# The maximum of the next input over partitions: two small products and a row maximum in place of a GpSimd all-reduce

## The edit

`reduce_u` is no longer called for sequences 1 to 8; sequence 0 keeps it. For the others TensorE turns the column `umax` into a row by a product with the identity (`turn_max`, "m1" in the tail), VectorE takes the maximum of that row (`row_max`), and TensorE spreads the one number over 128 partitions by a product with a row of ones (`spread_max`, "m2"). Both products write the PSUM bank `ps_yo`, and `scale_u` reads it there, so the first `new_state` of a stage waits for `scale_u`. `measure_u` moves ahead of the last output tile in VectorE's tail, and two decoding units move behind that tile, with `row_max` between them. The load, the measuring and the reduction for a ninth sequence, which does not exist, go. The projection piece Z0 moves from slot 22 to slot 23.

```diff
-HEAD = ["a0", "e0", "Z4", "a1", "e1", "Z5", "e2"]
+HEAD = ["a0", "e0", "Z4", "m1", "a1", "e1", "Z5", "e2", "m2"]
-TAIL = {"pro": ["x7", "Z5", "Z2", "a0", "Z3", "e0", "a1", "e1", "e2"], ...
+TAIL = {"pro": ["x7", "Z5", "Z2", "a0", "Z3", "e0", "a1", "m1", "e1", "e2", "m2"], ...
-BODY_USES = [... (22, "Z0"), (24, "Z1"), ...
+BODY_USES = [... (23, "Z0"), (24, "Z1"), ...
...
# SyncE
-                sp.wait_ge(u_max, nb + 1)
+                sp.wait_ge(u_max, nb)
-                    if n == 8 and st.proj is not None:
+                    if n == 8 and b + 2 < nb:
                         load_u(b + 2, True)
# TensorE
+            def turn_max(b):
+                pe.wait_ge(u_max, b + 1)
+                need(pe, q3_free, b - 1)
+                mm(ps_yo[0:1, 0:P], umax[:, :], ident[:, :], start=True, stop=True).then_inc(u_turned, 1)
+
+            def spread_max(b):
+                pe.wait_ge(u_row, b)
+                mm(ps_yo[:, 0:1], ones_row[:, :], umax_row[:, :], start=True, stop=True).then_inc(u_all, 1)
...
                 if c == 0:                      # new_state
                     need(pe, q3_free, b)
+                    if b + 1 < nb:
+                        pe.wait_ge(u_scale, (b + 1) * 5 + 1)
# VectorE
+            def row_max(b):
+                dve.wait_ge(u_turned, b)
+                v.tensor_reduce(umax_row[:, :], ps_yo[0:1, 0:P], AX.X, ALU.max).then_inc(u_row, 1)
...
-                ch.step(v.tensor_scalar(utmp[:, 0:1], umax_all[:, :], 1e-30, None, ALU.max))
+                most = umax_all[:, :] if b == 0 else ps_yo[:, 0:1]
+                ch.step(v.tensor_scalar(utmp[:, 0:1], most, 1e-30, None, ALU.max))
...
+                if b + 2 < nb:
+                    measure_u(b + 2)
+                use_in(st, SLOTS, "o")
+                norm_tile_end(st, TT - 1)
                 for k in DECODE_LATE[st.kind]:
                     for part in range(4):
                         decode(b, k, part)
-                use_in(st, SLOTS, "o")
-                norm_tile_end(st, TT - 1)
-                if st.proj is not None:
-                    measure_u(b + 2)
+                    if k == 2 and b + 2 < nb:
+                        row_max(b + 2)
...
+            row_max(1)                           # VectorE, ahead of the first body
             body(Stage("body", 0))
# GpSimd
                 ln_root(b, TT - 1)
-                if st.proj is not None:
-                    reduce_u(b + 2)
...
-            reduce_u(1)
             body(Stage("body", 0))
```

More of the change, by code:

```diff
@@ L70 @@
 LOG1P = [2.0000000078777487, 0.6666631593508026, 0.40024853723499904, 0.27961418834331303, 0.2817465726538725]
-HEAD = ["a0", "e0", "Z4", "a1", "e1", "Z5", "e2"]
+HEAD = ["a0", "e0", "Z4", "m1", "a1", "e1", "Z5", "e2", "m2"]
 PRO_ORDER = ["dt", "B", "C", "x0", "x1", "x2", "x3", "x4", "Z0", "x5", "Z1", "x6", "Z4"]
-TAIL = {"pro": ["x7", "Z5", "Z2", "a0", "Z3", "e0", "a1", "e1", "e2"], "body": ["x6", "x7", "Z3", "o3", "q3"] + HEAD, "last": ["o3", "q3"]}
+TAIL = {"pro": ["x7", "Z5", "Z2", "a0", "Z3", "e0", "a1", "m1", "e1", "e2", "m2"], "body": ["x6", "x7", "Z3", "o3", "q3"] + HEAD, "last": ["o3", "q3"]}
 NA = 2
@@ L82 @@
 BODY_USES = [(0, "Z6"), (1, "Z7"), (5, "dt"), (6, "B"), (8, "C"), (9, "x0"), (11, "x1"), (12, "o0"), (13, "q0"), (17, "x2"),
-             (19, "x3"), (20, "o1"), (21, "q1"), (22, "Z0"), (24, "Z1"), (25, "x4"), (27, "x5"), (28, "o2"), (29, "q2"), (30, "Z2")]
+             (19, "x3"), (20, "o1"), (21, "q1"), (23, "Z0"), (24, "Z1"), (25, "x4"), (27, "x5"), (28, "o2"), (29, "q2"), (30, "Z2")]
 LAST_USES = [(0, "Z6"), (1, "Z7"), (12, "o0"), (13, "q0"), (20, "o1"), (21, "q1"), (28, "o2"), (29, "q2")]
@@ L113, in __init__ @@
         uses = {"pro": PRO_USES, "body": BODY_USES, "last": LAST_USES}
-        uses = {k: u + [(SLOTS, name) for name in TAIL[k] if name[0] not in "ae" and name != "q3"] for k, u in uses.items()}
+        uses = {k: u + [(SLOTS, name) for name in TAIL[k] if name[0] not in "aem" and name != "q3"] for k, u in uses.items()}
         self.uses, self.tail = uses[kind], TAIL[kind]
@@ L293, in build @@
         umax_all = sb("umax_all", [P, 1])
+        umax_row = sb("umax_row", [1, 1])
+        ones_row = sb("ones_row", [1, P])
         uscale = sb("uscale", [P, 1])
@@ L398, in build @@
         u_max = sem("u_max")
+        u_turned = sem("u_turned")
+        u_row = sem("u_row")
         u_all = sem("u_all")
@@ L966, in tail @@
                         exponents(st.proj, int(name[1]))
+                    elif name[0] == "m":
+                        if st.proj + 1 < nb:
+                            (turn_max if name == "m1" else spread_max)(st.proj + 1)
                     else:
@@ L1622, in body @@
                         decode(b, k, part)
-                use_in(st, SLOTS, "o")
-                norm_tile_end(st, TT - 1)
-                if st.proj is not None:
-                    measure_u(b + 2)
+                    if k == 2 and b + 2 < nb:
+                        row_max(b + 2)
             ch = Chain(dve, pro_dve, W_SCALED, 0)
             v.memset(ones[:, :], 1.0)
+            v.memset(ones_row[:, :], 1.0)
             v.memset(half[:, :], -0.5)
```

## What the kernel has to compute

```python
def mamba(u):                                  # one sequence, 512 x 512
    z, xBC, dt = split(u @ in_proj_w.T)
    x, B, C = split(silu(causal_conv4(xBC) + conv_b))
    dt = softplus(dt + dt_bias)
    y = chunked_scan(x, dt, -exp(A_log), B, C) + x * D   # chunks of 64 tokens
    yg = y * silu(z)
    return (yg * rsqrt(mean(yg * yg) + eps) * norm_weight) @ out_proj_w.T

x = layernorm(u + mamba(u))
g, up = split(x @ w_gate_up.T)                 # 4-bit weights, decoded
h = (silu(g) * up) @ w_down.T
out = layernorm(x + h / rms(h))
```

## Where the time went without the edit

| what | value |
|---|---|
| time, median of three | 1775.61 us |
| profiled execution | 1776.51 us, span 1774.7 us |
| TensorE busy | 1533.9 us (86%), granted clock 0.943 |
| VectorE busy | 1303.9 us (73%) |
| ScalarE busy | 942.7 us (53%) |
| GpSimd busy | 1088.9 us (61%) |
| one body stage (stretch 379 to 526 us) | TensorE 125.76, VectorE 104.43, ScalarE 69.36, GpSimd 87.12 of 147.00 us |
| feed-forward layer (1230 to 1774 us) | TensorE 529.06 of 544.00 us |

### Its profile

The page is one execution under the profiler, slowest core; times in us unless marked ns, Lnnn a source line. Parts: engine busy times, 40 slices in busy tenths (PEclk is TensorE's granted clock), DMA queues, the critical chain, the costliest instruction groups (busy, mean ns, idle before and its releaser), DMA issues.

```text
span 1774.7 us, 39351 instructions
## 1 busy us (share of the span) xinstructions
PE 1533.9 (86%) x14368; PEld 825.0 (46%) x14368; DVE 1303.9 (73%) x1994; ACT 942.7 (53%) x1611; POOL 1088.9 (61%) x1085
## 2 busy tenths in 40 slices
PE   2779969978987996996996997778999999999998
PEld 1354544544554564454454555443344444444443
DVE  6669658759758876965975885886777777778774
ACT  3565345355445453544535444525767666667662
POOL 0248628727826845853862872775877776777773
PEclk9999989989997997998998999888999999999999
DMA  7040151142132125014114204731112212123011
GB/s 229 10 104 20 28 113 53 29 95 59 26 96 70 25 51 118 17 45 110 40 28 100 64 19 101 201 45 48 49 48 72 69 46 78 54 54 83 25 36 60
DMA packets 240878, 116.13 MB, mean 65 GB/s; under 512 B 159988, under 2 KB 211888, under 8 KB 240688
## 3 DMA queue, kind: packets, MB, share of 16 engines
q1 hardware_dynamic: 240688, 113.67, 25.0%
HBM read 80.57 MB, written 26.76 MB: 60 GB/s over the span
## 4 chain that ended last, share of the span: by engine, by line
PE 59%; DVE 21%; issue 10%; ACT 6%; POOL 2%; DMA 1%; DVEq 0%; ACTq 0%; SPq 0%; POOLq 0%
PE ps_in L854 9%; PE ps_in L816 8%; PE ps_in L988 7%; PE ps_in L832 7%; PE ps_yd L1003 6%; PE ps_yo L1003 5%; DVE pre L1364 5%; PE ps_t L988 4%; PE ps_s L988 4%; PE ps_yd L902 2%; DVE mix L1452 2%; PE ps_yo L914 2%; PE ps_d L890 2%; PE ps_s L927 1%; DVE u_lo L1351 1%
## 5 line engine op out<-in xcount | busy, mean ns | idle before, releaser
L1154 ACT ACTIVATE decay<-ps_d 128x512 f32<-128x512 f32 x256 | 149.2, 594 | 262.6 <-PE ps_d L890 143.1
L1791 POOL TENSOR_TENSOR xend<-xpad,decay 128x256 f32<-128x256 f32 x256 | 201.1, 808 | 77.6 <-PE ps_yo L927 41.7
L854 PE MATMUL ps_in<-w_out,zg 128*128 128x512 f32 x512 | 230.3, 603 | 0.0
L1364 DVE SCALAR_TENSOR_TENSOR pre<-ps_in,cws,pre 128x511 f32<-128x511 f32 (+2 forms) x240 | 179.1, 747 | 50.5 <-ACT pre L1079 44.7
L1452 DVE TENSOR_TENSOR mix<-decay,gb 128x1024 f32<-128x1024 f32 x128 | 186.0, 1453 | 28.1 <-ACT decay L1154 26.0
L1898 POOL TENSOR_TENSOR gate_sum<-gate_sum,gate_part 128x512 f32<-128x512 f32 x88 | 142.2, 1616 | 88.5 <-DVE gate_part L1710 88.1
L816 PE MATMUL ps_in<-u_hi,w_hi 128*128 128x256 f16 x512 | 145.6, 284 | 35.2 <-DVE msv L1511 28.2
L890 PE MATMUL ps_d<-rhs_d,lhs_d 94*128 94x512 bf16 x256 | 98.2, 410 | 84.0 <-ACT decay L1154 84.0
L854 PEld LDWEIGHTS ps_in<-w_out,zg 128*128 128x128 f32 x512 | 95.8, 192 | 129.7 <-issue 128.7
L816 PE MATMUL ps_in<-u_lo,w_hi 128*128 128x256 f16 x512 | 145.1, 283 | 0.0
L816 PE MATMUL ps_in<-u_hi,w_lo 128*128 128x256 f16 x512 | 145.0, 283 | 0.0
(11 more groups left out here) (204 smaller groups left out, 4016.4 us busy)
## 6 DMA issues: line engine op xcount, KB each, us to landing
ebc<-e_dram SPq DMA_DIRECT2D x256, 64.0 KB, 2.8
u<-u_t SPq DMA_DIRECT2D x9, 1024.0 KB, 5.2
res<-u_tok SPq DMA_DIRECT2D x32, 256.0 KB, 4.3
x_dram<-res SPq DMA_DIRECT2D x32, 256.0 KB, 2.3
xa<-x_dram SPq DMA_DIRECT2D x8, 1024.0 KB, 5.6
xr<-x_dram SPq DMA_DIRECT2D x32, 256.0 KB, 2.7
out<-xr SPq DMA_DIRECT2D x32, 256.0 KB, 2.0
fw_words<-gu_words SPq DMA_DIRECT2D x32, 176.0 KB, 2.7
```

Source lines behind the costliest of these rows:

```text
L854: last = mm(ps_in[bk][:, :], zg[:, k, tt * P:(tt + 1) * P], w_out[:, k, :], start=(k == 0), stop=(k == CT - 1))
L1154: ac(decay[:, n % NG, :, :].rearrange("p a b -> p (a b)"), ps_d[n % 2][:, :], ACT.Exp).then_inc(e_done, 1)
L1364: ins = v.scalar_tensor_tensor(pre[:, m, d:L], ps_in[bk][:, 0:L - d], cws[:, m, k:k + 1], pre[:, m, d:L], ALU.mult, ALU.add)
L1791: g_.tensor_tensor(xend[:, pairs, :], xpad[:, c % 2, pairs, :], decay[:, g, :, CH - 1:CH].broadcast_to([P, CT, 2 * HD]), ALU.mult).then_in ...
```

## Forecast, written ahead of the run

GpSimd's all-reduce was taken to bound the stage boundaries. 91.5 us saved, less 4 us for added steps and 8 us for loads, with a us or so a boundary perhaps back, left about 86 us: 1689 us, between 1673 and 1711.

## On the chip

Change in run time: -3.6%.

The changed kernel takes 1707.97 us (median of four runs, 1705.08 to 1713.36) against 1774.39 us for the kernel before (four runs): ratio 0.9635, 95% interval 0.9599 to 0.9671, or 66.4 us less. Its profiled execution took 1707.62 us, with a span of 1705.8 us.

The account below looks back on a forecast made before the run.

Parts of the forecast that it names:

- The main cause: At a stage boundary GpSimd's all-reduce, not a busy engine, bounds the kernel; VectorE and ScalarE do nothing in 10.40 us.
- about 13 us each: GpSimd's 119.0 us of idle time "issue" around nine all-reduces, taken as about 13 us each.
- The size at a middle boundary: At six of the eight boundaries, removing the all-reduce was to save about 12.2 us each, all on the path.
- the added steps: Two products and a row maximum, each about 0.15 us long, were to cost 0.5 us a boundary, 4 us.
- TensorE's clock: After the pause it is 0.50; without the pause a us or so a boundary may come back.
- TensorE's head start in the pause: TensorE does 3.29 us of work during the pause; this lead was to be lost in part.
- counting all eight boundaries: The all-reduce comes off all eight boundaries, 91.5 us, all of it on the path.
- The first boundary: From prologue to stage 0: about 7 us saved, from VectorE's 6.9 us wait for the scale, partly hidden by the prologue.
- The last boundary: Before the last stage: 11.3 us saved, where the reduction is for a sequence that does not exist.
- The cost of loads that come due sooner: Residual rows, decays and words are wanted 12 us sooner; priced at 1 us a boundary, 8 us.
- Z0 a slot later: Moving projection piece Z0 a slot was to be worth nothing.

## Looking back

### Why the prediction was right in the main and its gain 20 us too high

**The main cause held.** The prediction said that GpSimd's all-reduce, and not a busy engine, bounds the boundary between two stages: while it ran, GpSimd made no `xend`, ScalarE could not reuse its decay tiles, and VectorE waited. Six middle stages fell from 143.6 to 132.5 us, 66.8 us together, which is the whole measured gain of 66.4 us within the spread of the runs. With the all-reduce alone put back into the changed kernel, everything else of the change kept, the kernel took 1755.18 us instead of 1707.97 us, and ScalarE stood still again, for 8.4 to 9.5 us at each of the six middle boundaries. The other 19 us came with an all-reduce that begins sooner, 2.8 us a boundary on average by GpSimd's timeline, 17 us in six; the products take away that part of the pause as well.

One reading on the way to it was wrong, though no term of the sum rests on it. The prediction spread 119.0 us of idle time ahead of nine all-reduces evenly, "about 13 us each". In the trace two of the nine, in the prologue, hold 21.6 and 33.8 us, in which GpSimd mostly had no input to work on. The other seven hold 8.8 to 9.4 us ahead of the record, and 7.2 to 8.3 us behind it that this sum does not count.

**The size at a middle boundary was nearly right.** The prediction took ScalarE's wait, 12.2 us, as the gain, took off about 1.5 us for the added steps and the loads that come due sooner, and gave back about 1 us for TensorE's clock. Measured are 11.1 us. The six waits add up to 71.1 us (11.85 us each; the 12.2 us of one boundary stood for all six), so 4.3 us in all are left for everything else. The new steps are small, but each is longer than the 0.15 us assumed (0.38 us a product and 0.27 us for the row maximum). TensorE's waits for rows at these boundaries are 2.6 to 5.3 us each, and no cost of them shows: with the residual loads moved behind the rows they all but vanished and the stages were no shorter (133.1 against 132.5 us). What the clock gave back, and what TensorE's head start in the pause was worth, no run tells apart; the granted clock of the whole kernel rose from 0.943 to 0.970.

**The step that failed: counting all eight boundaries.** The prediction added about 7 us for the first boundary and 11.3 us for the last. The stretches that hold them grew by 0.7 us and shrank by 0.5 us, so 18.3 us forecast there stand against nothing, and that is nearly all of the 20 us between the forecast gain of 86 us and the measured 66 us. The measured time is inside the forecast range, 3 us below its upper end of 1711 us.

- *The first boundary* had no pause to remove. VectorE's wait ahead of the scale in the kernel before:

```profile
111.91 0.15 DVE L1339 TENSOR_SCALAR utmp<-umax_all 128x1 f32<-128x1 f32 x1 [6.88 <-ACT zg L1109]
```

  and in the kernel after:

```profile
114.26 0.16 DVE L1363 TENSOR_SCALAR utmp<-ps_yo 128x1 f32<-128x1 f32 x1 [7.16 <-ACT zg L1128]
```

  The wait is the same without the all-reduce. The releaser named there, ScalarE's gate tile `zg`, does not tell this boundary from the middle ones, because the profile names it at all seven. What held the gate tile does. In the kernel before it waited for TensorE's last product of Z7 here, and no decay tile ahead of it stood still:

```profile
108.55 0.59 ACT L1154 ACTIVATE decay<-ps_d 128x512 f32<-128x512 f32 x1
...
111.08 0.69 ACT L1109 ACTIVATE zg<-ps_in,uundo 128x512 f32<-128x512 f32 x1 [1.73 <-PE ps_in L816]
```

  At the second boundary it came right behind a decay tile that had waited 12.16 us for GpSimd's `xend`, and VectorE's wait ahead of the scale was 14.95 us:

```profile
248.65 0.69 ACT L1109 ACTIVATE zg<-ps_in,uundo 128x512 f32<-128x512 f32 x1
249.48 0.15 DVE L1339 TENSOR_SCALAR utmp<-umax_all 128x1 f32<-128x1 f32 x1 [14.95 <-ACT zg L1109]
```

  GpSimd's timeline in the kernel before shows why the first boundary is different:

```profile
96.93 0.38 POOL L1781 PARTITION_ALL_REDUCE umax_all<-umax  x1 [33.82 <-issue]
106.25 1.03 POOL L1805 TENSOR_TENSOR y<-xs,dskip 128x512 f32<-128x512 f32 x1 [8.95 <-ACT xpad L1137]
```

  Its input was ready at 90.7 us, while the prologue still ran, and GpSimd was back at 106.25 us, before ScalarE's next decay tile at 108.55 us, which followed the tile ahead of it without a wait. From the scale on, the first four chunks of stage 0 end at the same distances in both kernels (5.8, 16.2, 29.9 and 41.7 us). The stretch from the start to the last mean square of stage 0 scatters a little: 224.8 to 225.7 us in the four kernels that kept the first boundary as before, 225.6 to 226.2 us in the three without its all-reduce, and 228.3 us where the all-reduce was put back into the changed kernel. The prediction took an idle time in front of the right instruction for an idle time caused by the all-reduce.

- *The last boundary* had a pause of 11.3 us, and it went: chunk 0 of the last stage ends 18.6 us behind the last mean square of the stage before, where it ended at 28.3 us. One chunk later the gain has shrunk to 2.1 us (35.6 against 37.7 us). VectorE's timeline there, in the kernel after:

```profile
1039.39 0.68 DVE L1510 TENSOR_TENSOR y<-ps_yd,y 128x512 f32<-128x512 f32 x1
1042.96 1.23 DVE L1515 TENSOR_TENSOR state_d<-state,dec 128x1024 f32<-128x1024 f32 x1 [1.10 <-DMA dec<-end_dram]
1051.30 0.40 DVE L1454 TENSOR_SCALAR fw_words<-fw_words,to_top 128x352 int32<-128x352 int32 x1 [7.11 <-DMA fw_words<-gu_words]
...
1056.32 0.68 DVE L1510 TENSOR_TENSOR y<-ps_yd,y 128x512 f32<-128x512 f32 x1
```

  Only the last stage decodes words of its own this early, from its slot 4 on; the others begin theirs in slot 29. SyncE's queue in the same stretch (start, length of issuing, transfer) shows when those words are asked for:

```profile
1032.46 2.87 SPq L589 DMA_DIRECT2D res<-u_tok  x4
1035.52 3.65 SPq L570 DMA_DIRECT2D ebc<-e_dram  x8
1039.71 0.33 SPq L559 DMA_DIRECT2D dec<-end_dram  x1
1040.17 0.80 SPq L579 DMA_DIRECT2D rhs_d<-cs_dram  x1
1041.02 0.80 SPq L581 DMA_DIRECT2D lhs_d<-ld_dram  x1
1042.01 4.00 SPq L570 DMA_DIRECT2D ebc<-e_dram  x8
1046.12 0.60 SPq L620 DMA_DIRECT2D dn_dram<-fw_hi  x1
1046.76 1.47 SPq L620 DMA_DIRECT2D dn_dram<-fw_lo  x1
1048.34 0.68 SPq L609 DMA_DIRECT2D fw_words<-gu_words  x1
```

  The queue issues one transfer behind the other with no gap above 0.6 us from 1027.35 to 1051.70 us. VectorE is ready for the words 23.4 us behind the mean square, they are asked for at 27.6 us, and they are there 3.0 us later, which is near the 2.7 us that such a load takes in this kernel at the median. They come late because they are asked for late. In the kernel before they were asked for at 24.7 us, 0.8 us behind the end of VectorE's pause, but VectorE came to them only at 31.9 us, when they had landed:

```profile
1111.54 0.72 SPq L605 DMA_DIRECT2D fw_words<-gu_words  x1
...
1118.74 1.18 DVE L1430 TENSOR_SCALAR fw_words<-fw_words,to_top 128x352 int32<-128x352 int32 x1
```

  So the pause hid SyncE's queue of loads. That the pause is worth little there by itself is shown: with the last all-reduce, and the load and the measuring that feed it, taken from the kernel before, the kernel took 1771.75 us against 1773.86 us, and waits of 6.73 us for words and 5.41 us for rows appeared. Which of the loads would have to go is open. Moving the residual loads or the decoding of the last stage to later slots shortened VectorE's wait for the words (to 5.97 and to 2.66 us), but neither made the kernel measurably faster, and in the second case TensorE then waited 7.73 us for rows of a later chunk. Whether SyncE's issuing could be shortened, or the transfers behind it would then hold, was not tried.

**The cost of loads that come due sooner** was priced at 1 us at every boundary. Nothing of it shows at the middle ones; at the last one the waits for loads left 2.1 us, one chunk later, of the 9.7 us by which chunk 0 ended sooner. A single average hid that the stages use what they load at different times.

**Z0 a slot later** was given no worth, and it was not run alone. In the kernel with the all-reduce put back, about 0.8 us a stage is left over for it and the rest of the new order together.

The last stage of a single profile is not sharp: against 121.8 us in the kernel before it took 118.6 and 124.2 us in the two kernels in which only a load or the decoding was moved and the all-reduce was kept, and 118.2 us with only the last all-reduce, its load and its measuring taken away. The shares of the first and last boundary are therefore read from the waits and chunk times, not from the length of that stage.

### What to carry to other kernels

An engine's wait in front of an operation is worth its length only if the operation that is taken away ends it. Read each occurrence, not the sum over all of them, and follow the releaser one step further: here the same tile was named at all seven waits, and only what had held that tile told the six that would shrink from the one that would stay. A pause of all engines also hides loads, so ask for each place separately when the first thing after the pause is loaded and when it is used; where the stage uses it at once, the pause turns into a wait for the load. A reduction over partitions of one column can go through two tiny products and a row maximum for about a microsecond, provided they stand where TensorE and VectorE have other work to do.

### What the runs showed of the hardware

The record of the all-reduce is short; what is long is the time ahead of it and behind it. In the prologue of the kernel before two of them stand in a row. GpSimd had been idle since 2.5 us; the first stands at 24.14 us, 6.0 us behind its ready input, the second at 24.43 us, and VectorE waits 1.93 us in all for the second:

```profile
24.14 0.38 POOL L1781 PARTITION_ALL_REDUCE umax_all<-umax  x1 [21.60 <-issue]
24.43 0.45 POOL L1879 PARTITION_ALL_REDUCE maxes_all<-maxes  x1
```

Between ordinary operations each one cost GpSimd 13.8 to 14.9 us in the kernel with the all-reduce put back: at the third boundary 6.2 us from the last operation to its record, 0.38 us of record and 8.1 us to the next operation, though its input lay ready. The Trainium skill, "GPSIMD Engine Reference", section 2.1 Instruction dispatch, says that the first call to a freshly loaded GpSimd kernel pays about 6 us for loading code, with no instruction to be seen in the profile. The 6.2 us ahead of the record agree with that in size, but here such a gap comes back at all six middle boundaries (5.8 to 6.3 us). The 8.1 us behind it are as invisible, and no run here shows what GpSimd does in either.
